# Expert outputs added inside the next attention, one block for attention and experts, and dummy matmuls in TensorE's waits

### What does this kernel compute?

```python
# layers 0, 1 and 3: attention over ctx, then experts
x = x + attention(norm(x), ctx)          # layer 0: 4 heads; layers 1 and 3: 16 heads of 16
gates = softmax(router(layer_norm(x)))   # 8 experts, the best two of each token
for e in best_two(gates):
    x = x + share[e] * (act(n @ W1[e] + b1[e]) @ W2[e] + b2[e])   # layer 3: two gates, no bias
# layer 1 applies its second expert to the result of the first, and then a layer norm
# layer 2: mLSTM over ctx, then a channel mix
```

### Which lines change?

- Attention and experts of a layer become one block: each engine runs the program of the one, then that of the other.
- Layer 0 has no combine. Its outputs are loaded two batches at a time into a ring (`Handed`), and layer 1's attention adds those of batch b + 2 and makes its statistics in five parts between the row maxima of batch b. Layer 3's attention makes its statistics in the same way, without the addition.
- The first two experts' weights are loaded by SyncE behind the attention's loads, no longer by ScalarE at the head of the expert block.
- `keep_busy` gives TensorE matmuls that nobody reads: at the tail of both 16-head attentions, at the head of each expert stage, and before layer 1's second pass.
- Buffers of attention and combine share one tensor (`took`), the mLSTM loads the context again, and layer 0's attention has its steps in another order (v is made in another bank, the last batches' norms come earlier).

The core of the diff, indentation ignored:

```diff
+def keep_busy(pe, G, bank, n):
+    for _ in range(n):
+        pe.matmul(bank[:, 0:S], G.const("ident"), G.consts[:, 0:S], start=True, stop=True)
+
+def in_one_block(nc, PS, rt, attend, experts):
...
+    with nc.Block() as block:
...
+        @block.tensor
+        def _(pe):
+            of_attention()
+            attend.tensor(pe)
+            of_experts()
+            experts.tensor(pe)
+
+class Handed:
...
+    def load(self, eng, b):
+        rows = self.yout[2 * S * b:2 * S * (b + 1), :].rearrange("(i p k) d -> p i (k d)", i=TPB, k=2)
+        eng.dma_start(self.ring[:, b % 2, :, :, :].rearrange("p i k d -> p i (k d)"), rows).then_inc(self.landed[b % 2], 16)
 def mha_block
...  sync
+            if incoming and b >= 2:
+                sync.wait_ge(summed, b - 1)
+                incoming.load(sync, b)
...  gpsimd
-            layer_norm_root(pool, G, rstd, var_eps, var_ready, rstd_ready)
-            pool.wait_ge(rstd_ready, 1)
...
+                pool.wait_ge(var_ready, b + 1)
+                pool.tensor_tensor(rstd[:, pair], var_eps[:, pair], G.mhalf(TPB), ALU.pow).then_inc(rstd_ready, 1)
+                pool.wait_ge(rstd_ready, b + 1)
...  vector
+        def arrive(b, part):
+            tiles, pair = (TPB * b, TPB * b + 1), slice(TPB * b, TPB * (b + 1))
+            after(vector, arrived_s, arrived[0])
+            if part < 2:
+                if not incoming:
+                    return
+                if part == 0:
+                    vector.wait_ge(incoming.landed[b % 2], 16 * (b // 2 + 1))
+                for i, t in enumerate(tiles):
+                    ins = vector.scalar_tensor_tensor(out=X[:, t, :], in0=incoming.ring[:, b % 2, i, part, :],
+                                                      scalar=incoming.share[:, part, t:t + 1], in1=X[:, t, :],
+                                                      op0=ALU.mult, op1=ALU.add)
...
+            elif part == 2:
+                for t in tiles:
+                    ins = vector.bn_stats(stats[:, t, :], X[:, t, :])
+            elif part == 3:
+                for t in tiles:
+                    ins = vector.bn_aggr(moments[:, t, :], stats[:, t, :])
             else:
-                layer_norm_stats(vector, X, stats, moments, var_eps, stats_done, var_ready)
+                vector.tensor_scalar(var_eps[:, pair], moments[:, pair, 1], LN_EPS, None, ALU.add).then_inc(var_ready, 1)
...
+        for part in range(5):
+            arrive(0, part)
             vector.memset(nmax[:, :, :, :], 0.0).then_inc(zeros_ready, 1)
             vector.memset(vaug[:, :, :, :, :], 1.0).then_inc(ones_ready, 1)
+        for part in range(5):
+            arrive(1, part)
...
                     maximum(2 * u + 1)
+            if b + 2 < B and 1 <= s <= 5:
+                arrive(b + 2, s - 1)
...  tensor
                 scores(u)
+            if b == B and s >= 2:
+                keep_busy(pe, G, ps_s[0], 2)
 def moe_block
...  sync
+        for n in range(WB - 1):
+            load(sync, n)
...
+        if leaving:
+            for b in range(2):
+                leaving.load(sync, b)
+        for t in () if leaving else range(NT):
...  scalar
-            for n in range(WB - 1):
-                load(n)
...  vector
-            else:
+        elif not leaving:
                 combine(vector)
...  tensor
                 rt.count(pe, B - 2)
+        keep_busy(pe, G, PS[7], 6)
                 rt.turn(pe, B - 1)
                 rt.route(pe, B - 1)
+        keep_busy(pe, G, PS[7], 2)
                 rt.count(pe, B - 1)
+        keep_busy(pe, G, PS[7], 22)
...
+            if p:
+                keep_busy(pe, G, PS[7], 24)
                 transposes(0)
 def mlstm
+            sync.dma_start(context[:, :, :], G.ctx_rows).then_inc(context_landed, 16)
...
+            pool.wait_ge(context_landed, 16)
```

More of the change, by code:

```diff
@@ L77, in semaphores, with __init__, of_attention, of_experts @@
     return sem
+class Programs:
+    def __init__(self, sync, gpsimd, scalar, vector, tensor):
+        self.sync, self.gpsimd, self.scalar, self.vector, self.tensor = sync, gpsimd, scalar, vector, tensor
+def in_one_block(nc, PS, rt, attend, experts):
+    def of_attention():
+        rt.in_banks([PS[0]], [PS[1]], PS[1])
+    def of_experts():
+        rt.in_banks([PS[0], PS[1]], [PS[2], PS[3]], PS[4])
+    with nc.Block() as block:
+        @block.sync
+        def _(sync):
+            attend.sync(sync)
+            experts.sync(sync)
+        @block.gpsimd
+        def _(pool):
+            attend.gpsimd(pool)
+            experts.gpsimd(pool)
+        @block.scalar
+        def _(act):
+            of_attention()
+            attend.scalar(act)
+            of_experts()
+            experts.scalar(act)
+        @block.vector
+        def _(vector):
+            of_attention()
+            attend.vector(vector)
+            of_experts()
+            experts.vector(vector)
+        @block.tensor
+        def _(pe):
+            of_attention()
+            attend.tensor(pe)
+            of_experts()
+            experts.tensor(pe)
 class Chain:
@@ new lines, in mha_block, with place, sync_program @@
+    bo_added, added = sem("bo_added"), sem("added")
+    bq, bk = vec[:, 0:2 * DC], vec[:, 2 * DC:4 * DC]
+    bv, bo = vec[:, 4 * DC:4 * DC + D], vec[:, 4 * DC + D:4 * DC + 2 * D]
+    ps_x, ps_q, ps_o, ps_m = PS[0], PS[1], PS[6], PS[7]
+    ps_s, ps_t = [PS[2], PS[3]], [PS[4], PS[5]]
+    def place(i):
+        return i // 8, i // 4 % 2, 32 * (i % 4)
+    def sync_program(sync):
+        for b in range(B):
+            after(sync, v_done, b - 1)
+            sync.dma_start(ctxT[:, b % 2, :, :], ctx_t[b].rearrange("(c p) n -> p c n", p=P)).then_inc(ctx_landed[b % 2], 16)
+            if incoming and b >= 2:
+                sync.wait_ge(summed, b - 1)
+                incoming.load(sync, b)
@@ L581 @@
+    return Programs(sync_program, gpsimd_program, scalar_program, vector_program, tensor_program)
 CAP_TILES = B * S // R + 1
@@ new lines, in moe_block @@
+    weights_landed = [sem(f"weights{q}_landed") for q in range(WB)]
+    shifted, weight_ready, share_s = sem("shifted"), sem("weight_ready"), sem("shares")
+    took_landed = [sem(f"took{t}_landed") for t in range(NT)]
+    added, stats_done = [sem("first_added"), sem("both_added")], sem("stats_done")
+    z_ready, z_root, scaled, gained, out_stored = sem("z_ready"), sem("z_root"), sem("scaled"), sem("gained"), sem("out_stored")
+    shifted_x = sem("shifted_x")
+    went_on = sem("went_on")
+    ps_t, ps_y, ps_h = PS[4], PS[5], [PS[6], PS[7]]
@@ new lines, in moe_block, with ends_of, each_expert, rows_of @@
+    passes = [Pass(sem, p) for p in range(2 if BOOST else 1)]
+    width = [ROW, LATER]
+    pads = [[sb(f"pad{p}{k}", [P, width[p]]) for k in range(2)] for p in range(len(passes))]
+    zeroed = sem("zeroed")
+    def ends_of(eng, p):
+        return [eng.value_load(rt.bounds[0:1, p, 0, e:e + 1], min_val=0, max_val=TILES) for e in range(E)]
+    def each_expert(ends, body):
+        for e in range(E):
+            body(e, ends[e - 1] if e else 0, ends[e])
+        return ends[-1]
+    def rows_of(eng, p, e):
+        start = eng.value_load(rt.bounds[0:1, p, 1, e:e + 1], min_val=0, max_val=E * CAP_TILES)
+        return lambda j: rt.rows(p)[bass.ds(((j + start).with_bounds(min_val=0, max_val=E * CAP_TILES - 1)) * R, R), :]
@@ new lines, in load, with scalar_program, expert @@
+    def load(eng, n):
+        q, e = n % WB, n % E
+        for i in reversed(range(UP)):
+            eng.dma_start(up[q][i][:, :, :], weights[i][e].rearrange("(c p) n -> p c n", p=P)).then_inc(weights_landed[q], 16)
+        eng.dma_start(down[q][:, :, :], weights[UP][e].rearrange("(c p) n -> p c n", p=P)).then_inc(weights_landed[q], 16)
+    def scalar_program(act):
+        rt.turned(act, B - 1)
+        if BOOST:
+            rt.weigh(act, B - 1)
+        act.wait_ge(rt.ends_ready, 1)
+        rt.pad(act, 0, pads[0], range(1, 5))
+        if not BOOST:
+            act.wait_ge(shifted, 1)
+            act.activation(weight[:, :, :], weight[:, :, :], ACT.Exp).then_inc(weight_ready, 1)
+        if not GLU:
+            act.wait_ge(biases_landed, 32)
+        act.wait_ge(rt.bounds_ready, 1)
+        for p, at in enumerate(passes):
+            prime(act, at.gate_ready)
+            if not GLU:
+                prime(act, at.hT_ready[0])
+            ends = ends_of(act, p)
+            def expert(e, lo, hi):
+                n = E * p + e
+                if n + WB - 1 < E * len(passes):
+                    if e:
+                        act.wait_ge(at.y_done, PRIMED + lo)
+                    elif p:
+                        act.wait_ge(passes[0].y_done, PRIMED + count)
+                    load(act, n + WB - 1)
+                with act.Fori(lo, hi) as j:
+                    act.wait_ge(at.h_done, PRIMED + 2 * j + 1)
+                    if GLU:
+                        act.wait_ge(at.gated, PRIMED + j)
```

(259 more changed lines are left out.)

1997 lines of the change are left out of this document (813 added, 1184 removed).

### What does the profiler show before the change?

How to read it: one execution, slowest core, us unless ns; L and a number is a source line. 1 busy time by engine, 2 the same in 40 slices (tenths; PEclk the granted TensorE clock), 3 DMA queues, 4 the chain that set the end, 5 groups by cost and what they waited for, 6 DMA issues and landing times. The chain is left out here.

```text
span 1683.4 us, 29823 instructions
## 1 busy us (share of the span) xinstructions
PE 1223.3 (73%) x9320; PEld 974.4 (58%) x9320; DVE 870.3 (52%) x2624; ACT 444.4 (26%) x1000; POOL 479.3 (28%) x495
## 2 busy tenths in 40 slices
PE   5877399927898974968941367548689898489991
PEld 4665299825565653867830156536456565478881
DVE  5766334453465653334555667656346565333334
ACT  3544011103545530111100111123355553110000
POOL 0243522213224234241135047510322422311110
PEclk9999699968999995988975877769799998699996
DMA  7000533230000007634431000000000000524216
GB/s 220 1 27 27 189 116 118 93 125 26 8 27 21 28 23 264 198 102 144 134 89 50 0 1 0 0 20 13 13 8 27 21 27 17 196 76 146 92 43 211
DMA packets 87017, 123.72 MB, mean 73 GB/s; under 512 B 11552, under 2 KB 61344, under 8 KB 86656
## 3 DMA queue, kind: packets, MB, share of 16 engines
q1 hardware_dynamic: 45360, 49.84, 9.9%
q10 hardware_dynamic: 30208, 40.65, 7.3%
q0 software_dynamic: 11344, 31.92, 5.1%
HBM read 84.24 MB, written 38.13 MB: 73 GB/s over the span
## 5 line engine op out<-in xcount | busy, mean ns | idle before, releaser
L1308 PEld LDWEIGHTS bank<-f_xT,f_up 128*128 128x128 f32 x2144 | 262.8, 196 | 8.8 <-DVE f_xT L1185 3.5
L1308 PE MATMUL bank<-f_xT,f_up 128*128 128x128 f32 x2144 | 264.1, 280 | 2.1 <-DVE f_xT L1185 2.1
L333 DVE TENSOR_REDUCE mha_nmax<-bank 128x2 f32<-128x512 f32 x256 | 170.2, 687 | 176.5 <-PE bank L452 176.1
L1317 PE MATMUL bank<-f_down,f_hT 128*128 128x256 f32 x832 | 202.5, 387 | 15.6 <-DVE f_hT L1219 15.6
L452 PE MATMUL bank<-mha_k,mha_q 32*128 32x256 f32 x1024 | 151.1, 413 | 51.4 <-DVE mha_nmax L333 36.2
L269 ACT ACTIVATE mha_probT<-bank 128x512 f32<-128x512 f32 x256 | 139.1, 598 | 157.5 <-PE bank L460 157.5
L1317 PEld LDWEIGHTS bank<-f_down,f_hT 128*128 128x128 f32 x832 | 152.0, 193 | 39.5 <-issue 21.9
L460 PE MATMUL bank<-mha_q_top,mha_k 32*128 32x256 f32 x1024 | 149.7, 411 | 2.2 <-DVE mha_q_top L342 2.0
L452 PEld LDWEIGHTS bank<-mha_k,mha_q 32*128 32x128 f32 x1024 | 91.3, 189 | 93.0 <-DVE mha_nmax L333 54.4
L1048 POOL DMA_INDIRECT yout<-f_y,f_to x66 | 63.3, 960 | 283.4 <-DVE f_y L1243 164.6
L781 POOL DMA_INDIRECT rows<-r_src,r_slots x96 | 95.6, 996 | 143.3 <-DVE r_slots L774 112.0
(11 more groups left out here) (287 smaller groups left out, 2271.2 us busy)
## 6 DMA issues: line engine op xcount, KB each, us to landing
f_up<-in_W ACTq DMA_DIRECT2D x32, 512.0 KB, 4.6
f_down<-in_W ACTq DMA_DIRECT2D x24, 512.0 KB, 5.0
f_xt<-rows SPq DMA_DIRECT2D x88, 132.0 KB
f_took<-yout SPq DMA_DIRECT2D x32, 256.0 KB, 5.6
f_xt<-rows SPq DMA_DIRECT2D x20, 264.0 KB, 2.8
mha_ctxT<-in_ctxT SPq DMA_DIRECT2D x16, 256.0 KB, 2.7
f_up<-in_V ACTq DMA_DIRECT2D x8, 512.0 KB, 3.7
f_down<-in_Wout ACTq DMA_DIRECT2D x8, 512.0 KB, 6.6
```

Source lines behind the costliest of these rows:

```text
L333: vector.tensor_reduce(nmax[:, p, :, at], ps_s[n % 2][:, :].rearrange("p (k s) -> p k s", s=S), AX.X, ALU.min).then_inc(max_ready, 1)
L1308: ins = pe.matmul(into, up[q][i][:, c, m * P:(m + 1) * P], xT[:, c, :], start=c == 0, stop=c == DC - 1)
L1317: ins = pe.matmul(ps_y[:, 0:D], hT[:, m, :], down[q][:, m, :], start=m == 0, stop=m == HC - 1)
```

### What were the times without the change?

| what | before |
|---|---|
| time, median of 3 (lowest to highest) | 1691.76 us (1682.06 to 1693.95) |
| the profiled execution's own time | 1685.01 us |
| its span | 1683.4 us |
| PE busy | 1223.3 us (73%) |
| DVE busy | 870.3 us (52%) |
| POOL busy | 479.3 us (28%) |
| ACT busy | 444.4 us (26%) |
| mean granted clock of PE | 0.876 |

### Did it help?

Run time went down by 3.4%.

The changed kernel takes 1629.99 us, the median of ten runs (1620.61 to 1637.89), against 1690.03 us for the kernel before in the same comparison: a ratio of 0.966, 95% interval 0.963 to 0.970. The profiled execution took 1631.95 us, with a span of 1630.3 us.

The account below looks back on a forecast made before the run. Seams where the matrix engine stands idle or slow set the time; 17 + 5 + 12 + 16 - 6 - 3 = 41, with earlier weights about 45 us, from 1691.76 to 1646, eight times in ten between 1618 and 1670.

Parts of the forecast that it names:

- the dummy matmuls: Filling the wait at three attention-to-experts seams and before the second pass, they return about 4 us each: 16 us.
- Adding layer 0's outputs inside the next attention: Between layer 0's experts and the second attention, only the first of eight batches stays ahead; about 17 us gained.
- What that costs inside the attention: Added work falls into attention stretches with TensorE busy 9.61 and VectorE 7.80 of 10 us; most fits, 6 us charged.
- the way in which the forecast was to fail: VectorE's added 30 us over both attentions delays row maxima, dummies hold back real matmuls; near 1700 us, slower by over 1%: 0.04.
- One block: At three seams from attention to experts, GpSimd's wait goes and its DMAs issue under the attention's tail; 4 us each, 12.
- weights loaded earlier: Expert weights loaded earlier leave the queues to the rows; some more gain, taking the sum of 41 to about 45 us.
- the six DMA issues run ahead of the last addition: At each attention-to-experts seam, GpSimd's six DMAs, 3.28 us before the root, would be issued under the attention's tail.
- work in a wait returns the clock to what follows: After the seams experts run at the lower clock, granted 0.54; dummies filling the wait should return about 4 us there.
- the price of about 4 us at each place: Dummies' gain at each of three seams and before the second pass, about 4 us, 16 us in all.
- Keeping one batch of statistics ahead of layer 3's attention: The third attention keeps one batch of the statistics that crowd 1170 to 1180 us; 5 us gained.
- The context loaded a second time: Ahead of the mLSTM, the second load of the context costs 3 us.

### Why was the prediction right, and which of its terms were not?

The prediction said 1646 us with a range of 1618 to 1670, and 1630 us came out: 60 us were gained where 45 were forecast. That the total came out in the range was partly luck, since two errors cancelled: one term, the dummy matmuls, was nearly worthless, and the largest gain was in no term.

- **The main cause: the order of steps in layer 0's attention, about 22 us.** The reordering stood in the list of what changes, and the prediction had no term for it. With the new order alone in the kernel before, the time was 1661.2 us against 1691.0, and this attention ended at 154.3 us instead of 175.1. With ScalarE's and TensorE's part of it alone (and v in another bank) it was 1666.6 against 1686.9, and the end at 154.4. With VectorE's and GpSimd's part alone it was 1716.7 against 1691.0, and with v's bank as well 1689.2 against 1687.0, no gain. So ScalarE's and TensorE's part brought it; which of its moves did was not run apart, and what follows is the reading of the traces. Before, ScalarE's copy of turned probabilities stood between the exponents of one batch and waited up to 4.9 us for TensorE, 44.6 us in all; with that part alone these waits are 14.7 us. VectorE's reciprocals in turn waited 14.1 us for exponents between 50 and 165 us. No engine of this stage had been full, TensorE 98.8 us busy of the 125 from 50 to 175, which was the sign that a chain between engines set the period of 21 us. The page "TensorE: Matmul & The Clock Gate" of the Trainium skill states in its table at the head that ScalarE, VectorE and GpSimd take their instructions strictly in order; the trace agrees, since an exponent whose row maximum was there at 120.82 us stood behind the copy that waited 4.75 us and began at 128.28.
- **Adding layer 0's outputs inside the next attention: forecast 17 us, rightly sized.** From the last expert output to the next attention's first projection the kernel lost 18.6 us. With the additions back in a pass of their own it took 1644.0 us, 14.0 more; the rest of the old pass was the statistics, which were not put back by themselves.
- **What that costs inside the attention: forecast 6 us, measured about 2.** The second attention took 253.3 us with the additions and 251.0 without, and 251.8 and 253.8 in two other profiles with them, so the cost is small and not clear of the scatter. VectorE went from 139.0 us busy there to 161.6 and still waited 59.2 us for TensorE's scores, so there was room, and the way in which the forecast was to fail, row maxima delayed one for one by some 30 us, did not come.
- **One block: forecast 12 us at the three passages from an attention to its experts, and about 4 more for weights loaded earlier; measured 9.6 for both.** With a block for each part again, which also puts the weight loads behind the meeting of the engines, the kernel took 1639.6 us; the three passages are 7.9 us of that. The forecast had the six DMA issues run ahead of the last addition; at layer 1 they still ended at 589.62 us, behind it (588.09), because GpSimd had scattered rows until 586.34. From before to after this passage gave 1.9 us instead of 4.
- **Dummy matmuls: forecast 16 us, measured about nothing.** Without any of them the kernel took 1631.2 us against 1630.0; by the profiles they bring 3.3 us over the four expert stretches with what stands ahead of them. Two steps failed. The first is that work in a wait returns the clock to what follows: at layer 0 the dummies held the granted clock at 0.99 and ended at 177.99 us; 3.2 us later, with a single turn of rows between, the first tile ran at the lower level, 1.2 GHz (granted 0.50), and took 3.78 us, and at layer 1 it was the same. The second is the price of about 4 us at each place: where the clock was up at the first tile, before layer 3's experts and before layer 1's second pass, what followed became 1.3 and 2.7 us shorter, and before the second pass the dummies lasted until 717.23 us, 1.7 us longer than the rows needed, which took most of it back. The same page of the Trainium skill says in Part 1 that the slower clock is the resting state and that activity lifts it; the trace agrees with that (0.50 in ten idle microseconds, 0.99 with dummies).
- **Smaller terms.** Keeping one batch of statistics ahead of layer 3's attention was put at 5 us. That attention lost 4.3 us between the two profiles, and the medians over all profiles are 263.6 us with the old statistics and 257.4 with the new, but single ones range from 252.8 to 266.5, so the size is not settled. The context loaded a second time was put at 3 us, and the stretch with the mLSTM grew by 2.1. Neither was run by itself.

### What carries over to other kernels?

Where a stage has no full engine, look for an instruction that waits in the middle of an in-order engine's program while work that is ready stands behind it, and try the ready work first. Work for an engine that waits anyway can be moved into a stage in which it has room; here VectorE went from 55% to 64% busy in an attention that took 251.8 us before and 253.3 after. Before counting on dummy matmuls, look where they end against where the data lands, and how much the stage behind them gains when its first matmuls do run at the upper level: here that was 1.3 and 2.7 us.

### What did the runs show that was not expected?

- Half of a reordering was worse than none: VectorE's half alone cost 1.7%, as it moved an addition behind which a projection waited through a shared bank, 21.7 us in six waits. With v in another bank the loss was gone.
- 74.1 us of extra matmuls raised the mean granted clock from 0.889 (without them) to 0.907 and cut the busy time of TensorE's other matmuls from 1212.7 us to 1198.4, and yet changed the time by 1.2 us in 1630, inside the spread of the runs.
